# Quaternion attentions: VectorE sums the products with the values and TensorE turns only the result

### Which function is being tuned?

```python
def _to_quaternion(x):
    p1 = jnp.diff(x, axis=1, prepend=x[:, :1])
    p2 = jnp.roll(x, 1, axis=2)
    p3 = jnp.cos(x)
    return jnp.stack([x, p1, p2, p3], axis=-1)

def _attention(x, aw, ab, pw, pb):
    qkv = (x @ aw + ab).reshape(B, S, H, 3 * HD)
    q, k, v = jnp.split(qkv, 3, axis=-1)
    qk = _hamilton(_to_quaternion(q), _to_quaternion(k))
    qkv_p = _hamilton(qk, _to_quaternion(v))
    # component 0: qk0 * v0 - qk1 * v1 - qk2 * v2 - qk3 * v3
    f = jnp.fft.fftn(qkv_p.astype(jnp.complex64), axes=(-3, -2))
    out = jnp.fft.ifftn(f * _spectral_filter(S), axes=(-3, -2)).real
    a = out[..., 0] * (1.0 + 0.1 * _modulation(S))
    return a.reshape(B, S, E) @ pw + pb
```

### Which lines change?

VectorE now keeps a running result in its first buffer: `dve_take` subtracts the products of components 1, 2 and 3 with the values from that of component 0, in SBUF. TensorE no longer opens banks 0 and 1 with zeros, nor turns four products by accumulating matmuls; it turns the one result by transposes, in two halves of two tiles. The last two sums (`pe_sum` 11 and 12) follow each other with no turn between them. The order of the projections changes as well: the third projection comes before the first difference, and the fourth after it.

```diff
--- before.py
+++ after.py
@@ -1761,14 +1761,11 @@
                     if each or h:
                         ins.then_inc(self.summed, 1)
 
-            def pe_turn(self, pe, l, i, tiles):
-
-                pe.wait_ge(self.c_ready, 5 * l + i + (1 if tiles[0] == 0 else 2))
-                for t in tiles:
+            def pe_turn(self, pe, l, h):
+                pe.wait_ge(self.c_ready, 2 * l + h + 1)
+                for t in (2 * h, 2 * h + 1):
                     for k in range(K2):
-                        ins = pe.matmul(ps[:, k, t * P:(t + 1) * P], self.c[i][:, t, k * P:(k + 1) * P],
-                                        const("negative" if i else "ident"), start=False,
-                                        stop=(i == 3 and t == T - 1))
+                        ins = pe.transpose(ps[:, k, t * P:(t + 1) * P], self.c[0][:, t, k * P:(k + 1) * P], ident)
                 return ins
 
             def pe(self, pe, s, l):
@@ -1776,10 +1773,10 @@
                 pe.wait_ge(stage_done, s)
                 self.pe_project(pe, l, 0)
                 self.pe_project(pe, l, 1)
+                self.pe_project(pe, l, 2)
                 self.pe_diff(pe, l, 0)
-                self.pe_project(pe, l, 2)
+                self.pe_project(pe, l, 3)
                 self.pe_diff(pe, l, 1)
-                self.pe_project(pe, l, 3)
                 self.pe_diff(pe, l, 2)
                 self.pe_diff(pe, l, 3)
                 b = self.buffers
@@ -1796,16 +1793,10 @@
                 self.pe_sum(pe, l, 8, 1, b[0], -1, last=True)
                 self.pe_sum(pe, l, 9, 2, b[2], -1)
                 self.pe_sum(pe, l, 10, 2, b[3], 1, last=True)
-                pe.wait_ge(self.c_ready, 5 * l + 1)
-                for k in range(K2):
-                    pe.matmul(bank(k), zero_row, consts[0:1, 0:CHUNK], start=True, stop=False)
-                self.pe_turn(pe, l, 0, range(T))
                 self.pe_sum(pe, l, 11, 3, b[4], 1)
-                self.pe_turn(pe, l, 1, range(T))
                 self.pe_sum(pe, l, 12, 3, b[1], 1, last=True, each=True)
-                self.pe_turn(pe, l, 2, range(T))
-                self.pe_turn(pe, l, 3, range(0, 2))
-                self.pe_turn(pe, l, 3, range(2, 4)).then_inc(self.cT_psum, 1)
+                self.pe_turn(pe, l, 0)
+                self.pe_turn(pe, l, 1).then_inc(self.cT_psum, 1)
                 pbias = rows[0:1, l * D + row_at["aproj_b"][0]:(l + 1) * D + row_at["aproj_b"][0]]
                 for t in range(T):
                     pe.matmul(bank(4 + t, D), one_row, pbias, start=True, stop=False)
@@ -1894,8 +1885,16 @@
                 dve.wait_ge(self.summed, self.SUMS * l + need)
                 tiles = slice(0, T) if h is None else slice(2 * h, 2 * h + 2)
                 banks = ps[:, 2 * i:2 * i + 2, :].rearrange("p a (t d) -> p (a t) d", t=2)[:, tiles, :]
-                dve.tensor_tensor(self.c[i][:, tiles, :], banks, self.component(self.V, i, h), ALU.mult)\
-                    .then_inc(self.c_ready, 1)
+                dve.tensor_tensor(self.c[i][:, tiles, :], banks, self.component(self.V, i, h), ALU.mult)
+                dve.drain()
+
+            def dve_take(self, dve, i, h=None):
+
+                tiles = slice(0, T) if h is None else slice(2 * h, 2 * h + 2)
+                c = self.c[0][:, tiles, :]
+                ins = dve.tensor_tensor(c, c, self.c[i][:, tiles, :], ALU.subtract)
+                if h is not None:
+                    ins.then_inc(self.c_ready, 1)
 
             def dve(self, dve, s, l):
                 b = self.buffers
@@ -1947,11 +1946,14 @@
                 self.dve_values(dve, l, 1, 9)
                 used(6)
                 self.dve_product(dve, b[4], 0, 3).then_inc(self.product, 1)
+                self.dve_take(dve, 1)
                 used(7)
                 self.dve_product(dve, b[1], 3, 0).then_inc(self.product, 1)
                 self.dve_values(dve, l, 2, 11)
-                self.dve_values(dve, l, 3, 13, 0)
-                self.dve_values(dve, l, 3, 14, 1)
+                self.dve_take(dve, 2)
+                for h in range(2):
+                    self.dve_values(dve, l, 3, 13 + h, h)
+                    self.dve_take(dve, 3, h)
                 dve.wait_ge(self.cT_psum, l + 1)
                 dve.tensor_copy(self.cT[:, 1, :], bank(1)).then_inc(self.cT_dve, 1)
                 spectrum = const("spectrum").rearrange("p (k s) -> p k s", k=K2)
@@ -1968,7 +1970,6 @@
 
         half_pi = sb("half_pi", [P, 1])
         turn_bias = sb("turn_bias", [P, 2])
-        zero_row = sb("zero_row", [1, P])[0:1, :]
         spare = sb("spare", [P, 2 * (3 + 2 * LAYERS + 10)])
 
 
@@ -2531,7 +2532,6 @@
             pool.memset(half_pi[:, :], float(np.pi / 2))
             pool.memset(turn_bias[:, 0:1], ROUND)
             pool.memset(turn_bias[:, 1:2], -ROUND)
-            pool.memset(zero_row, 0.0)
             pool.memset(ln_mv[:, :, :], 0.0)
             pool.drain().then_inc(ones_ready, 1)
             first.pool(pool)
```

### Where does the old version spend its time?

The page is one execution under the profiler, slowest core; times in us unless marked ns, Lnnn a source line. Parts: engine busy times, 40 slices in busy tenths (PEclk is TensorE's granted clock), DMA queues, the critical chain, the costliest instruction groups (busy, mean ns, idle before and its releaser), DMA issues.

```text
span 2818.5 us, 48076 instructions
## 1 busy us (share of the span) xinstructions
PE 2528.5 (90%) x19822; PEld 1921.7 (68%) x19822; DVE 1601.2 (57%) x3267; ACT 1171.9 (42%) x1943; POOL 296.9 (11%) x266
## 2 busy tenths in 40 slices
PE   6999999898898878769889999978997999999768
PEld 3788888555455457458678888856996777777435
DVE  5655663253352536457577777745665766666332
ACT  3333333123222322333256666633443666666421
POOL 1221121000000000110121211100003111111000
PEclk9999999899999989879989999987998999999769
DMA  3000000201001011022110010011211010000132
GB/s 122 24 24 24 24 24 31 72 11 52 22 30 52 1 45 57 23 83 90 46 48 25 25 49 25 2 61 61 90 46 47 25 48 25 25 25 2 60 128 97
DMA packets 74638, 124.76 MB, mean 44 GB/s; under 512 B 5652, under 2 KB 56118, under 8 KB 74423
## 3 DMA queue, kind: packets, MB, share of 16 engines
q1 hardware_dynamic: 74424, 121.69, 12.5%
HBM read 121.16 MB, written 0.52 MB: 43 GB/s over the span
## 4 chain that ended last, share of the span: by engine, by line
PE 62%; issue 17%; DVE 13%; ACT 4%; DVEq 2%; POOL 1%; DMA 1%; POOLq 0%; SPq 0%; ACTq 0%
PE ps L1369 7%; PE ps L870 7%; PE ps L1346 5%; PE ps L888 4%; PE ps L855 4%; PE ps L813 3%; PE ps L856 3%; PE ps L243 2%; PE ps L1758 2%; PE ps L839 2%; PE ps L251 2%; PE ps L1740 2%; PE ps L366 2%; PE ps L1357 1%; PE ps L830 1%
## 5 line engine op out<-in xcount | busy, mean ns | idle before, releaser
L870 PE MATMUL ps<-consts,w 128*128 128x128 f32 (+1 forms) x1664 | 279.1, 281 | 31.1 <-DVE w L1145 15.8
L1137 DVE TENSOR_REDUCE scratch<-ps 128x1 f32<-128x512 f32 (+1 forms) x512 | 262.2, 568 | 41.7 <-PE ps L856 38.9
L1074 ACT ACTIVATE w<-ps 128x512 f32<-128x512 f32 x256 | 153.0, 597 | 275.9 <-PE ps L870 275.9
L1079 ACT ACTIVATE w<-ps,scratch 128x512 f32<-128x512 f32 (+1 forms) x384 | 256.2, 704 | 25.2 <-DVE scratch L1139 18.8
L1145 DVE COPY w<-ps 128x512 f32<-128x512 f32 (+1 forms) x256 | 125.0, 488 | 229.4 <-PE ps L870 228.9
L366 PE MATMUL ps<-rounded 128*128 128x512 f32 x984 | 237.9, 400 | 16.4 <-DVEq L482 12.6
L870 PEld LDWEIGHTS ps<-consts,w 128*128 128x128 f32 (+1 forms) x1664 | 195.3, 140 | 79.3 <-issue 36.9
L366 PEld LDWEIGHTS ps<-rounded 128*128 128x128 f32 x984 | 187.2, 193 | 60.5 <-DVEq L482 12.7
L1369 PE MATMUL ps<-scratch 128*128 128x256 f32 (+2 forms) x896 | 205.4, 383 | 0.0
L855 PE MATMUL ps<-rounded,hT_rounded 128*128 128x512 f32 (+1 forms) x512 | 202.0, 394 | 2.9 <-POOL rounded L1001 2.4
L813 PE MATMUL ps<-rounded 128*128 128x512 f32 (+1 forms) x768 | 187.7, 383 | 9.7 <-DVE rounded L1116 9.7
(11 more groups left out here) (367 smaller groups left out, 4264.5 us busy)
## 6 DMA issues: line engine op xcount, KB each, us to landing
scratch<-in_ctxT SPq DMA_DIRECT2D x32, 801.0 KB, 5.5
w<-in_w_l SPq DMA_DIRECT2D x16, 1024.0 KB, 7.5
scratch<-in_ctx SPq DMA_DIRECT2D x24, 512.0 KB, 5.5
w<-in_w_l SPq DMA_DIRECT2D x16, 512.0 KB, 4.4
w<-in_w_l SPq DMA_DIRECT2D x27, 256.0 KB, 3.1
scratch<-in_w_l SPq DMA_DIRECT2D x6, 1024.0 KB, 13.3
w<-in_fc_w SPq DMA_DIRECT2D x8, 512.0 KB, 4.6
w<-in_mproj_w SPq DMA_DIRECT2D x4, 1024.0 KB, 7.7
```

Of the source, the lines that this page charges most:

```text
L870: ins = pe.transpose(ps[0:n, 4, i * P:(i + 1) * P], self.p[J % 2][:, kt * P:kt * P + n], ident)
L1074: act.activation(o, i, ACT.Copy).then_inc(self.pT_act, 1)
L1079: act.activation(self.p[J % 2][:, a:z], ps[:, 0:4, :].rearrange("p a b -> p (a b)")[:, a:z], ACT.Exp, bias=self.st[:, J % 2:J % 2 + 1]).th ...
L1137: dve.tensor_reduce(part[:, c:c + 1], bank(c, self.WIDTHS[c]), AX.X, ALU.max)
```

### How fast was the old version?

| | before |
|---|---|
| time, median of 3 (lowest to highest) | 2818.08 us (2817.22 to 2819.08) |
| profiled execution: its time, its span | 2820.54 us, 2818.5 us |
| mean granted TensorE clock, share of full speed | 0.941 |
| TensorE busy | 2528.5 us, 90% |
| VectorE busy | 1601.2 us, 57% |
| ScalarE busy | 1171.9 us, 42% |
| first projection of layer 0, last of layer 3, start | 567.6 us, 920.3 us |
| chain of waits: TensorE, issue, VectorE | 62%, 17%, 13% |

### What was predicted before the run?

VectorE and TensorE were taken to bound the quaternion attention in turn. Gains of 5.4 and 1.2 us less 1.8 us for the clock left 4.8 us per layer, 19 us over four layers: 2799 us, range 2789 to 2809.

### Faster or slower?

New time over old: 0.9942, so faster.

| | before | after |
|---|---|---|
| time, median (lowest to highest), 5 runs each | 2818.9 us (2817.22 to 2819.91) | 2802.26 us (2798.03 to 2806.84) |
| ratio, 95% interval | | 0.9942 (0.9927 to 0.9956) |
| span of the profiled execution | 2818.5 us | 2800.4 us |
| mean granted TensorE clock | 0.941 | 0.939 |
| TensorE busy, VectorE busy | 2528.5, 1601.2 us | 2503.0, 1614.0 us |

The kernel is 16.6 us faster (0.6%), by the interval of the ratio 12 to 21 us. TensorE works 25.5 us less and VectorE 12.8 us more.

A forecast was written before the change was run, and what follows sets the result against it.

The forecast's parts named there:

- The new order of the projections gains 1.2 us a layer and reaches the end: First layer's projections: one difference fewer ahead puts the fourth in PSUM about 1.2 us earlier, carried to the attention's end.
- ScalarE's cosines leave room for it: In the attention, ScalarE's cosines would not hold up the 1.2 us gained by the earlier fourth projection.
- VectorE's own work will then set the end, 5.4 us sooner per layer: End of attention: VectorE's remaining subtractions and products, drains and last transposes end at 617.2 us instead of 622.6 us.
- The clock gives back 1.8 us a layer: Basis matmuls and what follows may run more at the 1.2 GHz level, an estimated loss of 1.8 us per layer.
- It does so because TensorE idles for some 2.5 us before the transposes: Before the transposes TensorE, busy there until now, idles about 2.5 us; this was the reason given for the clock loss.
- The way to the other side: Low clock from transposes through output projection and next stage's first matmuls costs some 7 us per layer: 2826 us; slower 0.02.
- The two gains: Per layer 5.4 us at the attention's end and 1.2 us from the projections, 6.6 us in all.

### Why was the prediction right, and where a step of it missed?

The main cause of the gain: the end of each of the four attentions no longer waits for TensorE to turn and add four products. VectorE keeps the running result, makes the first and most of the second of its three subtractions while TensorE still adds up the last components, and TensorE turns one result by eight transposes. From a fixed point in the middle of the layer to the copy of the turned result the four layers took 100.95 us before and 79.87 us after, 21.1 us less; 14.3 us of it is there at full clock, and 6.8 us is time at low clock that had lengthened TensorE's sums before. The reordered projections gave 6.0 us more ahead of that point. Against it, the bias, basis and output matmuls behind the copy grew from 39.41 to 49.89 us, because TensorE's granted clock was lower there (0.73 in the second layer, where it had been 1.00). 27.1 - 10.5 = 16.6 us, as is the difference of the medians (2818.9 to 2802.26 us); the spans of the two profiled executions differ by 18.1 us, 1.7 us of it ahead of the first layer.

- *The new order of the projections gains 1.2 us a layer and reaches the end.* Right: 6.03 / 4 = 1.5 us a layer, 1.37 us in each of the first three. With the order changed alone the kernel took 2812.56 us against 2817.99 us, and the front part of the layers shrank by 5.7 us.
- *ScalarE's cosines leave room for it.* Right, barely: in the first layer the last cosine ended at 592.40 + 1.66 = 594.06 us, the subtraction that VectorE finished meanwhile at 594.47 us.
- *VectorE's own work will then set the end, 5.4 us sooner per layer.* Right in what sets the end: with one of the three subtractions left out the copy came 1.13 us sooner in the last three layers, nearly all of its 1.22 us; TensorE's sums were not the limit. That the mean, 21.08 / 4 = 5.3 us, meets the 5.4 us is partly luck. The sum was made from the first layer, which gained 4.5 us: its transposes ran at low clock, 1.11 us for four and not 0.66 us. The next two gained 6.5 us and the last 3.6 us. In the last layer the stretch took 23.34 us before, at a granted clock of 1.00, and in the second 26.30 us at 0.89; after the change both took 19.8 us. The forecast had not asked how much low clock lay in the rows it started from (1.7 us in the first layer, by the same stretch of 23.34 us in the last).
- *The clock gives back 1.8 us a layer.* The sign was right, the term was mis-sized: 10.48 / 4 = 2.6 us. In the first layer, whose 5.40 us for the basis matmuls the forecast took as typical, the loss was 2.15 us; the other three had no low clock there before (9.43 us each) and lost 3.34, 1.65 and 3.34 us. It also fell partly on matmuls that the forecast did not name: in the first layer the four bias matmuls took 3.78 us and not 1.99 us.
- *It does so because TensorE idles for some 2.5 us before the transposes.* This step failed as it was put. The idle time was there, 2.17 us in the first layer and 1.82 us in the second. With two unused matmuls put into it the kernel took 2799.55 us and the output part 49.41 us, as good as unchanged. When more of the turn was made busy too, the clock stayed up, in three of four layers with the first of two ways and in all with the second: with one more unused matmul between the two halves the output part took 39.36 us (time 2794.12 us), with the transposes replaced by two-pass matmuls 37.72 us (2790.9 us, by the ratios to the kernel before 10 us under the change). The lull consists of the idle time, the short transposes and the wait of 0.71 us between the halves. The Trainium skill, in "TensorE: Matmul & The Clock Gate", section "PE-mode transpose", says that transposes do not count as TensorE being busy for its clock in the way other matmuls do. By that rule the transposes would belong to the lull; the two runs agree with it, yet do not prove it, as each also shortened the idle time between the halves, one to 0.21 us and the other to nearly nothing. The run with one subtraction left out does not fit a count of busy time, with the transposes or without them: in the 3.9 us up to the copy TensorE was busy for 2.37 us, less than with the two unused matmuls (3.29 of 4.1 us), and yet the clock behind it was 0.85 and not 0.73. It also reached the turn 1.1 us sooner.

The way to the other side, some 7 us a layer lost at low clock so that the kernel gets slower, did not come: the output part lost 2.6 us a layer. The forecast also read records as matmuls (the 32 records in 3.73 us are 16 two-pass matmuls, the eight basis records are four), which changes none of its terms.

The forecast of 2799 us was 3 us from the median. The two gains came to 27.1 us where it had 26.4 us, the loss to 10.5 us where it had 7.2 us, and the first of these agreements owes something to luck, as said.

Left open: how much each part of the lull counts, as neither further edit was run without the two unused matmuls; why the output part also shrank, to 42.80 us, in the run with one subtraction less, where the turn itself was the same and only came 1.1 us sooner, with 0.82 us of idle time before it; and why the new sums with the old order of the projections gained only about 4 us (2813.92 us; the output part there took 52.65 us). The profiled executions show low-clock stretches in other places of the layers too (before the change, on the sums in the first three layers and not in the last); how they are placed was not settled, and the kernel before itself ranged from 2808.91 to 2820.36 us in 19 runs of one series.

### What carries over to other kernels?

When two engines take turns at the end of a stage, count what each would still have to do after the last common input is there, and give the adding up to the one that can do it while the other is still busy; here 3.8 us of subtractions on VectorE replaced four turns and two zeroed banks on TensorE. Then look at the matmuls behind the place where work was taken away: more than a third of this gain (10.5 of 27.1 us) was lost in a stretch that nobody had edited, and it shows only if the stretch is timed before and after. Matmuls into a free bank and ordinary matmuls for the turn brought it back, some 10 us, although they are more work; filling only the largest gap with two unused matmuls did nothing here. And before a term is multiplied by the number of layers, look at the granted clock in each of them: one stretch took 23.34 us in one layer and 26.30 us in another, and only the shorter was free of low clock.

### What was not expected of the hardware?

- Two unused matmuls (a filler) before the turn removed 1.8 us of idle time in the second layer and changed nothing behind it: the basis matmuls took 6.74 us, and the granted clock of that stretch was 0.73, with it as without it.
- Transposes of 128 columns took 0.66 us for four, matmuls of the same data with the identity 1.16 us, and yet with the filler in place the slower way gave the faster kernel (ratio to the kernel before 0.9905, against 0.994 by transposes; the two intervals just touch, and the output part took 37.72 us against 49.41 us).
- Two parts of a change did not add up in time: 4.8 us and 7.1 us alone and 16.6 us together in the stretches of the profiled executions (medians 5.4, 4.1 and 16.6 us). The difference lies in the output part, which grew by 3.4 and 13.2 us in the parts and by 10.5 us in the whole.
- With VectorE setting the end, the stretch up to the copy took 19.8 us though TensorE's granted clock was 0.91; with TensorE setting it, 23.34 us at 1.00 and 26.30 us at 0.89. The change took TensorE's low clock off the critical path there, together with its work.
